# FP32 rows and adjacency blocks in layers 1 and 3 of a graph network, 14 dense tiles in layer 1 instead of 10

## The chip, the core and the metric

The kernel runs on one core of one Trainium2 chip. The metric is device time in microseconds from the start of the program to its end. Engines are called as in the profile: PE (TensorE), PEld (its weight loads), DVE (VectorE), ACT (ScalarE), POOL (GpSimd), SP (SyncE).

## What is computed

Three graph convolutions on 6250 nodes (49 tiles of 128, the last one short) and 100,000 edges sorted by destination, a self loop for each node, a residual and a layernorm:

```
deg = segment_sum(ones, dst) ; dinv = rsqrt(deg) ; norm = dinv[src] * dinv[dst]
h = x                                    # (6250, 256)
for W, b in ((W1, b1), (W2, b2), (W3, b3)):     # 256->512, 512->512, 512->256
    h = relu(segment_sum((h @ W)[src] * norm, dst) + b)
out = layernorm(x + h)
```

## The kernel before

Aggregation comes before the product in layer 1 (width 256), and after it in the others, so that tables of scaled rows with 256, 512 and 256 columns stand in device memory. A tile of 128 destination nodes is aggregated in one of two ways.

A gathered tile is a **window**: its edges fill up to 18 slots of 128 edges. POOL gathers the source rows of a slot with one indirect DMA (`window`, `gather`, L671), DVE makes the 0/1 matrices from slot to node (`prepare`, L892), and PE multiplies the two slot by slot into a PSUM bank (`slots`, `add_slot`, L1511 and L1515). DVE adds the tile's own rows (`take_sum`), ACT scales, PE transposes (`turn`, L1547), multiplies with W1 (`hidden`, L1555) and with the next weights (`product`, L1567), ACT writes `made` (`make`, L1289) and SP stores it into the next table (`store`, L493). The buffer of rows is single: a group of slots is gathered again when PE has used it.

A **dense tile** has its adjacency as 49 blocks of 128x128 counts. They are built on chip: DVE makes one-hots (`one_hots`), PE multiplies pairs of them (`build`, L1588) and ACT copies each pair into `made_tiles` (`keep_pairs`, L1325), eight pairs to a half tile. SP stores the tile in four pieces (`store_built`, L500), and `keep_pairs` waits for `tile_stored` before it writes into the same buffer again. The aggregation is then 49 block products with the layer's rows kept in SBUF (`dense_1`, L1612, in layer 1; `dense`, L1600, in layer 3, with blocks that ACT loads back, `load_blocks`, L1331).

Before the change the rows of dense tiles, and the gathered ones beside them, stand as three bf16 parts whose sum is the FP32 value (top, middle, low), in `parts` in SBUF and in `table_parts` in memory. Each accumulation is three bf16 matmuls. DVE makes the parts (`split_x` in layer 1, `split` in layer 2), SP stores them, and POOL waits for these stores before it gathers from them.

Order of the work. Layer 1: windows 0 to 8 by FP32 rows, then 10 **macros** of three windows (`PER`) and one dense tile each; the first and the last are written out, the others stand in a loop of two. In a macro the slots, the dense tile's blocks, the flows (turn, hidden, product) of the tiles ahead and the building of the next dense tile are interleaved on PE by their place in `ORDER`. Pairs are built in the last two windows of a macro, stores go out in its first two. Layer 2: 49 windows at width 512, with the other 14 dense tiles built beside. Layer 3: 25 windows and 24 dense tiles, one dense tile beside each window after window 0, in a loop of two.

## Time and profile before

| | us |
|---|---|
| median of 3 runs | 2496.0 (2494.5 to 2496.02) |
| the profiled execution | 2488.2, span 2486.4 |
| PE busy / POOL busy / DVE busy / ACT busy | 2271.8 / 1753.4 / 1027.0 / 521.7 |
| DMA | 568.24 MB, mean 229 GB/s |

A busy PE is not one at its peak, and matmul durations overlap: the spacing of starts is what a matmul costs in a row of them. An FP32 matmul is two records in the trace, each with a weight load of its own. A record's line names the helper that issued it.

### The profile page before, as it was taken

The numbers are of one execution on the slowest core, as the hardware profiler recorded it, in microseconds if no ns is written. First come the engines' busy times: TensorE is split into PE (matmuls) and PEld (weight loads), VectorE is DVE, ScalarE is ACT, GpSimd is POOL, SyncE is SP. The second block draws the span as 40 slices with busy tenths as digits, with TensorE's granted clock in tenths as the row PEclk, the third lists the DMA queues.
The fourth block names the chain that finished last, engine by engine and source line by source line (L and its number), as shares of the span: only waits on it lengthen the run. The fifth ranks groups of instructions, "written<-read, shape, count | busy, mean of one in ns | idle before, by whom it ended". The sixth has DMA issues, their size and how long they took to land.

```text
span 2486.4 us, 42327 instructions
## 1 busy us (share of the span) xinstructions
PE 2271.8 (91%) x13351; PEld 1562.8 (63%) x13352; DVE 1027.0 (41%) x1307; ACT 521.7 (21%) x1322; POOL 1753.4 (71%) x1837
## 2 busy tenths in 40 slices
PE   6977799898999998999999999999988799999998
PEld 6855577676777773444444444444444688888887
DVE  8877333233333313444444444444422233333332
ACT  6611223222222312222222222222211000000000
POOL 5177777777777756777777777777776776767674
PEclk9788999999999999999999999999999899999999
DMA  6335666666666656888888888888887888888784
GB/s 215 119 118 184 222 203 206 201 198 205 192 209 190 208 170 204 253 272 268 267 264 264 263 267 264 264 268 258 275 260 236 261 257 249 252 248 255 245 247 140
DMA packets 231550, 568.24 MB, mean 229 GB/s; under 512 B 39868, under 2 KB 95795, under 8 KB 231475
## 3 DMA queue, kind: packets, MB, share of 16 engines
q0 software_dynamic: 126752, 399.62, 54.6%
q1 hardware_dynamic: 88371, 126.81, 14.5%
q10 hardware_dynamic: 16352, 40.77, 4.9%
q8 instruction: 51, 0.84, 0.1%
q14 instruction: 24, 0.20, 0.0%
HBM read 476.69 MB, written 90.36 MB: 228 GB/s over the span
## 4 chain that ended last, share of the span: by engine, by line
PE 55%; POOL 16%; issue 13%; DMA 7%; POOLq 4%; DVE 3%; ACT 0%; ACTq 0%; DVEq 0%; SPq 0%
POOL rows L671 16%; PE ps_acc L1511 9%; PE ps_h L1600 8%; PE ps_T L1600 7%; PE ps_o L1567 6%; DMA rows<-table,idx 5%; PE ps_d L1612 5%; PE ps_acc L1515 5%; PE ps_d L1515 4%; PE ps_h L1555 3%; PE ps_d L1511 3%; POOLq L680 3%; PE ps_d L1469 2%; DMA rows<-table_parts,idx 1%; PE ps_e L1588 1%
## 5 line engine op out<-in xcount | busy, mean ns | idle before, releaser
L671 POOL DMA_INDIRECT rows<-table,idx x912 | 870.0, 954 | 300.9 <-issue 264.7
L671 POOL DMA_INDIRECT rows<-table_parts,idx x884 | 837.1, 947 | 324.0 <-issue 268.2
L892 DVE SCALAR_TENSOR_TENSOR sel<-ps_e,firsts,dstT 128x1152 f32<-128x1152 f32 (+1 forms) x222 | 314.7, 1418 | 684.9 <-PE ps_acc L1511 253.9
L1515 PE MATMUL ps_acc<-rows,sel 128*128 128x512 f32 (+2 forms) x1122 | 489.8, 568 | 82.8 <-DMA rows<-table,idx 55.5
L1515 PE MATMUL ps_d<-rows,sel 128*128 128x512 f32 (+1 forms) x850 | 413.3, 616 | 41.3 <-DMA rows<-table,idx 41.2
L1511 PE MATMUL ps_acc<-rows,sel 128*128 128x256 bf16 (+1 forms) x2196 | 360.1, 280 | 50.5 <-DMA rows<-table_parts,idx 21.7
L1515 PEld LDWEIGHTS ps_acc<-rows,sel 128*128 128x128 f32 x1122 | 209.2, 202 | 250.0 <-issue 149.3
L1511 PEld LDWEIGHTS ps_acc<-rows,sel 128*128 128x128 bf16 x2196 | 217.9, 100 | 93.9 <-issue 37.8
L1515 PEld LDWEIGHTS ps_d<-rows,sel 128*128 128x128 f32 x850 | 152.8, 195 | 196.4 <-issue 119.2
L1567 PE MATMUL ps_o<-w,hT 128*128 128x512 f32 (+1 forms) x784 | 269.2, 486 | 1.2 <-ACT hT L1272 1.2
L1612 PE MATMUL ps_d<-parts,made_tiles 128*128 128x256 bf16 x1470 | 229.2, 272 | 0.5 <-issue 0.4
L972 DVE TENSOR_TENSOR acc<-ps_acc,acc 128x256 f32<-128x256 f32 (+1 forms) x76 | 38.6, 508 | 456.4 <-PE ps_acc L1511 325.1
L1600 PE MATMUL ps_T<-parts,made_tiles 128*128 128x256 bf16 x1764 | 226.1, 273 | 0.2
L1600 PE MATMUL ps_h<-parts,made_tiles 128*128 128x256 bf16 x1764 | 225.6, 273 | 0.0
L1289 ACT ACTIVATE made<-ps_o,dinv 128x512 f32<-128x512 f32 (+1 forms) x98 | 56.8, 580 | 756.4 <-PE ps_o L1567 756.4
L1567 PEld LDWEIGHTS ps_o<-w,hT 128*128 128x128 f32 x784 | 145.7, 190 | 103.5 <-issue 92.5
L1600 PEld LDWEIGHTS ps_T<-parts,made_tiles 128*128 128x128 bf16 x1764 | 171.8, 98 | 22.7 <-issue 2.9
L1600 PEld LDWEIGHTS ps_h<-parts,made_tiles 128*128 128x128 bf16 x1764 | 172.6, 98 | 20.0
L1048 DVE TENSOR_TENSOR raw<-ps_e,lo 128x3136 bf16<-128x3136 f32 x48 | 163.9, 3415 | 0.0
L1612 PEld LDWEIGHTS ps_d<-parts,made_tiles 128*128 128x128 bf16 x1470 | 141.4, 98 | 31.9 <-issue 19.5
L1336 ACT ACTIVATE sd<-mv,eps 128x1 f32<-128x1 f32 x49 | 14.4, 294 | 532.9 <-DVE mv L983 532.9
L972 DVE TENSOR_TENSOR acc<-ps_d,acc 128x512 f32<-128x512 f32 (+1 forms) x37 | 22.4, 604 | 226.1 <-PE ps_d L1515 113.1
(190 smaller groups left out, 1902.8 us busy)
## 6 DMA issues: line engine op xcount, KB each, us to landing
built<-made_tiles SPq DMA_DIRECT2D x72, 384.0 KB
made_tiles<-built ACTq DMA_DIRECT2D x72, 384.0 KB
rows<-table,idx POOLq DMA_INDIRECT x912
rows<-table_parts,idx POOLq DMA_INDIRECT x884
table<-made SPq DMA_DIRECT2D x49, 256.0 KB
acc<-table SPq DMA_DIRECT2D x49, 256.0 KB
built<-made_tiles SPq DMA_DIRECT2D x24, 416.0 KB
made_tiles<-built ACTq DMA_DIRECT2D x24, 416.0 KB
```

What stands on the lines that cost most here:

```text
L671: pool.indirect_dma_start(out=to, out_offset=None, in_=its[0:nodes, :], in_offset=bass.IndirectOffsetOnAxis(ap=idx[:, of, k:k + 1], axis=0 ...
L680: pool.inc_swdge_sem([landed[g]], [16])
L892: v.scalar_tensor_tensor(to[:, k:k + FRONT, :], numbers.unsqueeze(1).broadcast_to([P, FRONT, P]), firsts[:, bass.ds(t, 1)], dstT[:, bass.d ...
L972: v.tensor_tensor(acc[:, 0:w], ps[:, 0:w], acc[:, 0:w], ALU.add).then_inc(sum_taken, 1)
L1048: v.tensor_tensor(hot_j, j_numbers.unsqueeze(1).broadcast_to([P, PER_HALF, QUADS]), lo[:, at].unsqueeze(2).broadcast_to([P, PER_HALF, QUAD ...
L1289: nc.scalar.activation(made[:, 0:w], ps_o[:, 0:w], ACT.Copy, scale=dinv[:, bass.ds(t, 1)]).then_inc(made_ready, 1)
L1511: ins = mm(to[:, 0:C], sel_parts[:, k, :], row[:, i * C:(i + 1) * C], start=start and i == 0, stop=stop and i == PARTS - 1)
L1515: return mm(to[:, 0:w], sel[:, k, :], rows_of[phase][:, k, 0:w] if first is None else first, start=start, stop=stop)
L1555: ins = mm(ps_h[:, m * P:(m + 1) * P], w1[:, k, m * P:(m + 1) * P], of[:, k * P:(k + 1) * P], start=(k == 0), stop=(k == KC - 1))
L1567: ins = mm(ps_o[:, 0:w], hT[:, m * P:(m + 1) * P], wt[:, m, :], start=(m == 0), stop=(m == KH - 1))
L1600: ins = mm(ps_dense[into], counts_of, parts[:, h, i, :], start=(h == 0 and i == 0), stop=(h == T - 1 and i == PARTS - 1))
L1612: ins = mm(ps_dense_1, making[of][:, h, :], parts[:, h, i, :], start=(h == 0 and i == 0), stop=(h == T - 1 and i == PARTS - 1))
```

## The change

`parts` becomes `whole`, one FP32 copy of the rows; `made_tiles` and the stored tiles `built` become FP32, so pieces of a tile double in bytes (768 or 832 KB). Every accumulation in layers 1 and 3 is one FP32 matmul. The splits on DVE, the tables of parts, their stores and the waits for them go. In layer 2 ACT's result goes straight into `whole` and SP stores it from there. Layer 1 has 14 dense tiles instead of 10 (10 instead of 14 are left to build in layer 2), so 35 windows instead of 39, and `PER` is 2: windows 0 to 6, then 14 macros of two windows and one dense tile. The blocks of a dense tile are cut 16 and 33 over the two windows.

```diff
-DENSE_1 = 10
+DENSE_1 = 14
 DENSE = 24
 QUAD = 4
-PARTS = 3
...
-    PER = 3
+    PER = 2
...
-
-        table_parts = [nc.dram_tensor("table0_parts", (T * P, PARTS * C), BF16).ap(), None,
-                       nc.dram_tensor("table2_parts", (T * P, PARTS * C), BF16).ap()]
...
-        built = nc.dram_tensor("built", (DENSE * P, T * P), BF16).ap()
+        built = nc.dram_tensor("built", (DENSE * P, T * P), F32).ap()
...
-        made_tiles = sb("made_tiles", [P, 2 * T * P], BF16)
+        made_tiles = sb("made_tiles", [P, 2 * T * P])
...
-        parts = sb("parts", [P, T, PARTS, C], BF16)
-        xs = parts[:, :, :, :].rearrange("p t i c -> p (t i c)")[:, 0:2 * T * C].bitcast(F32).rearrange(
-            "p (t c) -> p t c", c=C)
+        whole = sb("whole", [P, T, C])
+        xs = whole
...
-                        sp.dma_start(table[phase + 1][bass.ds(t * P, P), :], made[:, 0:w]).then_inc(stored, 16)
+                        its = made[:, 0:w]
+                        if phase == 1 and per == 1:
+                            its = whole[:, bass.ds(t, 1), :].rearrange("p a c -> p (a c)")
+                        sp.dma_start(table[phase + 1][bass.ds(t * P, P), :], its).then_inc(stored, 16)
...
-                    def store_parts(t):
-                        sp.wait_ge(part_ready, t + 1)
-                        sp.dma_start(table_parts[2][bass.ds(t * P, P), :],
-                                     parts[:, bass.ds(t, 1), :, :].rearrange("p a i c -> p (a i c)")).then_inc(parts_stored, 16)
...
-                        for t in range(2, len(X_DONE)):
-                            rows_and_store(t, t - 1)
-                            for u in range(X_DONE[t - 1], X_DONE[t]):
-                                store_x_parts(u)
...
-                        if phase == 2:
-                            pool.wait_ge(parts_stored, 16 * (T - 1))
                         pool.sem_inc(pool_step, 1)
-                        window(phase, nth_of_windows(phase, 0), WINDOWS[phase] % 2, None, LATE, phase == 2)
+                        window(phase, nth_of_windows(phase, 0), WINDOWS[phase] % 2, None, LATE)
                         pool.wait_ge(stored, 16 * T * phase)
-                        if phase == 2:
-                            pool.wait_ge(parts_stored, 16 * T)
                         pool.sem_inc(pool_step, 1)
...
-                        first_parts = True
-                        pool.wait_ge(x_parts_stored, 16 * len(X_UNITS))
...
-            def split_x(units):
-
-                for t, n, aside in units:
-                    whole = x_aside[:, t:t + n, :] if aside else xs[:, t:t + n, :]
-                    top, mid, low = (parts[:, t:t + n, i, :] for i in range(PARTS))
-                    step(v.tensor_copy(top, whole))
-                    step(v.scalar_tensor_tensor(ps_x[:, 0:n, :], whole, 1.0, top, ALU.mult, ALU.subtract))
-                    step(v.tensor_copy(mid, ps_x[:, 0:n, :]))
-                    step(v.tensor_tensor(low, ps_x[:, 0:n, :], mid, ALU.subtract))
-                    v_.sem_inc(x_split, 1)
...
-            def split(t):
-
-                v_.wait_ge(made_ready, nth(1, t) + 1)
-                top, mid, low = (parts[:, bass.ds(t, 1), i, :].rearrange("p a c -> p (a c)") for i in range(PARTS))
-                v.tensor_scalar(top, ps_o[:, 0:C], dinv[:, bass.ds(t, 1)], None, ALU.mult).then_inc(split_step, 1)
-                v_.wait_ge(split_step, 2 * t + 1)
-                v.scalar_tensor_tensor(ps_split, ps_o[:, 0:C], dinv[:, bass.ds(t, 1)], top,
-                                       ALU.mult, ALU.subtract).then_inc(o_split, 1)
-                v_.wait_ge(o_split, t + 2)
-                v.tensor_copy(mid, ps_split).then_inc(split_step, 1)
-                v_.wait_ge(split_step, 2 * t + 2)
-                v.tensor_tensor(low, ps_split, mid, ALU.subtract).then_inc(part_ready, 1)
 
...
-                act.wait_ge(dense_1_done, k + 1)
+                act.wait_ge(dense_piece, len(PIECES) * (k + 2))
...
-            def make(phase, t, s):
+            def make(phase, t, s, per=1):
                 w = WIDTH[phase + 1]
                 act.wait_ge(o_done, s + 1)
-                act.wait_ge(made_free, s + 1)
+                if phase == 1 and per == 1:
+                    to = whole[:, bass.ds(t, 1), :].rearrange("p a c -> p (a c)")
+                else:
+                    to = made[:, 0:w]
+                    act.wait_ge(made_free, s + 1)
                 act.sem_inc(act_step, 1)
-                nc.scalar.activation(made[:, 0:w], ps_o[:, 0:w], ACT.Copy, scale=dinv[:, bass.ds(t, 1)]).then_inc(made_ready, 1)
+                nc.scalar.activation(to, ps_o[:, 0:w], ACT.Copy, scale=dinv[:, bass.ds(t, 1)]).then_inc(made_ready, 1)
...
                             scale_dense(m - 1)
+                            if half is not None:
+                                keep_pairs(*half, range(0, PAIRS // 2))
                             keep_aggT(s, aggT[:, 0:C], 0)
+                            if half is not None:
+                                keep_pairs(*half, range(PAIRS // 2, PAIRS))
                             relus(s)
...
-            def add_slot(to, phase, k, first, in_parts, start, stop):
-                if in_parts:
-                    row = rows_parts[:, k, :] if first is None else first
-                    for i in range(PARTS):
-                        ins = mm(to[:, 0:C], sel_parts[:, k, :], row[:, i * C:(i + 1) * C], start=start and i == 0,
-                                 stop=stop and i == PARTS - 1)
-                    return ins
+            def add_slot(to, phase, k, first, start, stop):
                 w = WIDTH[phase]
                 return mm(to[:, 0:w], sel[:, k, :], rows_of[phase][:, k, 0:w] if first is None else first,
                           start=start, stop=stop)
...
-                    counts_of = blocks[into][:, h, :]
-                    for i in range(PARTS):
-                        ins = mm(ps_dense[into], counts_of, parts[:, h, i, :], start=(h == 0 and i == 0),
-                                 stop=(h == T - 1 and i == PARTS - 1))
+                    ins = mm(ps_dense[into], blocks[into][:, h, :], whole[:, h, :], start=(h == 0), stop=(h == T - 1))
...
-                        pe.wait_ge(x_parts, 1)
                         pe.wait_ge(dense_1_free, k + 1)
-                    for i in range(PARTS):
-                        ins = mm(ps_dense_1, making[of][:, h, :], parts[:, h, i, :], start=(h == 0 and i == 0),
-                                 stop=(h == T - 1 and i == PARTS - 1))
-                    if h == T - 1:
-                        ins.then_inc(dense_1_done, 1)
+                    ins = mm(ps_dense_1, making[of][:, h, :], whole[:, h, :], start=(h == 0), stop=(h == T - 1))
+                    if h in [hi_h - 1 for _, hi_h in PIECES]:
+                        ins.then_inc(dense_piece, 1)
...
-                DENSE_CUTS = [0, 11, 29, T]
+                DENSE_CUTS = [0, 16, T]
...
-                        steady(0, MACRO + PER * m + b, places, beside, s, in_parts=True, afresh=first and b == 0)
-
+                        steady(0, MACRO + PER * m + b, places, beside, s)
+
+                pe.wait_ge(x_scaled[0], 4)
```

How it moves instructions, at three places.

Layer 3's loop on PE, one slot and the blocks ahead of it, before (L1600 dense, L1511 slots):

```order
L1600 MATMUL ps_T<-parts,made_tiles 128x256 x9
L1526 REGISTER_ALU
L1511 MATMUL ps_d<-rows,sel 128x256 [waits landed1]
L1511 MATMUL ps_d<-rows,sel 128x256 x2
L1600 MATMUL ps_T<-parts,made_tiles 128x256 x9
L1511 MATMUL ps_d<-rows,sel 128x256 x3
L1600 MATMUL ps_T<-parts,made_tiles 128x256 x6
```

and in the changed kernel (L1492 dense, L1412 slots):

```order
L1492 MATMUL ps_T<-whole,made_tiles 128x256 x3
L1423 REGISTER_ALU
L1412 MATMUL ps_d<-rows,sel 128x256 [waits landed1]
L1492 MATMUL ps_T<-whole,made_tiles 128x256 x3
L1412 MATMUL ps_d<-rows,sel 128x256
L1492 MATMUL ps_T<-whole,made_tiles 128x256 x2
```

Each group of three bf16 matmuls has become one FP32 matmul.

ACT at the start of a macro in the loop of layer 1, first window, before (L1260, L1267 scale, L1277 copy of the transposed tile, L1272 relu):

```order
L1267 ISA [waits agg_ready,dense_1_done]
L1267 ACTIVATE post<-ps_d,dinv 128x256
L1268 REGISTER_ALU
L1277 ACTIVATE post<-ps_T 128x256 [waits agg_ready,turned]
L1272 ACTIVATE hT<-ps_h,b1T 128x128 [waits h_done]
L1272 ACTIVATE hT<-ps_h,b1T 128x128 x3
L1289 ACTIVATE made<-ps_o,dinv 128x512 [waits o_done,made_free]
L1277 ACTIVATE post<-ps_T 128x256 [waits turned]
L1272 ACTIVATE hT<-ps_h,b1T 128x128 [waits h_done]
L1272 ACTIVATE hT<-ps_h,b1T 128x128 x3
```

and changed (L1154, L1161 scale, L1223 copies of pairs into `made_tiles`, L1171 copy of the transposed tile):

```order
L1161 ACTIVATE post<-ps_d,dinv 128x256
L1162 REGISTER_ALU
L1218 ISA [waits agg_ready]
L1220 ISA [waits pair_built]
L1223 ACTIVATE made_tiles<-ps_e 128x49x8 [waits tile_stored0]
L1218 REGISTER_ALU
L1223 ACTIVATE made_tiles<-ps_l 128x49x8 [waits pair_built]
L1218 REGISTER_ALU
L1223 ACTIVATE made_tiles<-ps_e 128x49x8 [waits pair_built]
L1218 REGISTER_ALU
L1223 ACTIVATE made_tiles<-ps_l 128x49x8 [waits pair_built]
L1171 ACTIVATE post<-ps_T 128x256 [waits turned]
```

The copies of pairs, with the wait for `tile_stored0` at their head, have come from the second window of three into the first of two.

SP at the end of a macro in that loop and the start of the next, before (L488 own rows, L493 made rows, L500 pieces of a tile):

```order
L493 ISA [waits made_ready]
L493 DMA table<-made 128x512
L494 ISA
L500 ISA [waits stored,self_added]
L500 DMA built<-made_tiles 128x1536
L487 REGISTER_ALU
L488 ISA [waits acc_used]
L488 DMA acc<-table 128x256
L491 REGISTER_ALU
L493 ISA [waits made_ready]
L493 DMA table<-made 128x512
L494 ISA
```

and changed (L463, L471, L478 for the same):

```order
L471 ISA [waits made_ready]
L471 DMA table<-made 128x512
L472 ISA
L478 ISA [waits stored,self_added]
L478 DMA built<-made_tiles 128x1536
L462 ISA
L463 ISA [waits acc_used]
L463 DMA acc<-table 128x256
L476 REGISTER_ALU
L478 ISA [waits self_added]
L478 DMA built<-made_tiles 128x1664
```

The last piece of a tile is now the last thing that SP issues in a macro; the window that came after it is gone.

## Rows read from the trace of the kernel before

**Rows 1.** The page: busy time of each engine, share, instructions.

```profile
PE 2271.8 (91%) x13351; PEld 1562.8 (63%) x13352; DVE 1027.0 (41%) x1307; ACT 521.7 (21%) x1322; POOL 1753.4 (71%) x1837
```

**Rows 2.** Stretches by stage: layer 1 macros, layer 2, layer 3.

```profile
core 0: us, PE busy (x) PEld busy (x) DVE busy (x) ACT busy (x) POOL busy (x), PEclk, DMA share, GB/s
489.00:615.00 126.00, 117.86 (x872) 91.73 (x872) 42.77 (x36) 36.49 (x88) 91.74 (x98) 0.99 0.68 201
...
967.00:1575.00 608.00, 565.46 (x1724) 273.98 (x1723) 275.17 (x293) 144.60 (x346) 459.73 (x487) 0.97 0.84 263
...
1955.00:2475.00 520.00, 519.66 (x4746) 463.11 (x4744) 174.54 (x376) 13.84 (x47) 359.14 (x379) 1.00 0.79 242
```

**Rows 3.** Timeline of POOL in layer 1: start, us, what.

```profile
559.58 0.95 POOL L671 DMA_INDIRECT rows<-table_parts,idx  x1 [0.30 <-issue]
560.83 0.95 POOL L671 DMA_INDIRECT rows<-table_parts,idx  x1 [0.30 <-issue]
```

**Rows 4.** Timeline of PE in layer 3.

```profile
2060.97 2.13 PE L1600 MATMUL ps_T<-parts,made_tiles 128*128 128x256 bf16 x18
2062.94 0.49 PE L1511 MATMUL ps_d<-rows,sel 128*128 128x256 bf16 x3
```

**Rows 5.** Timeline of PE in the early windows of layer 1.

```profile
214.88 1.46 PE L1515 MATMUL ps_acc<-rows,sel 128*128 128x256 f32 x6
216.18 3.60 PE L1567 MATMUL ps_o<-w,hT 128*128 128x512 f32 x8
219.61 2.32 PE L1515 MATMUL ps_acc<-rows,sel 128*128 128x256 f32 x10
```

**Rows 6.** Timeline of PE in a macro of layer 1.

```profile
455.12 0.33 PE L1588 MATMUL ps_l<-raw 128*128 128x196 bf16 x2
455.30 0.49 PE L1612 MATMUL ps_d<-parts,made_tiles 128*128 128x256 bf16 x3
...
455.95 0.38 PE L1547 MATMUL ps_T<-ident,post 128*128 128x128 f32 x2
456.17 0.33 PE L1588 MATMUL ps_e<-raw 128*128 128x196 bf16 x2
...
458.47 1.95 PE L1555 MATMUL ps_h<-post,w 128*128 128x128 f32 x16
460.26 0.49 PE L1612 MATMUL ps_d<-parts,made_tiles 128*128 128x256 bf16 x3
```

**Rows 7.** Timeline at the start of window 7 of layer 1.

```profile
263.23 0.69 PE L1515 MATMUL ps_acc<-rows,sel 128*128 x2 [0.71 <-DVE acc L972]
```

**Rows 8.** Timeline around two stores in macros: PE after a product, SP.

```profile
361.72 0.49 PE L1612 MATMUL ps_d<-parts,made_tiles 128*128 128x256 bf16 x3
362.74 0.33 SPq L493 DMA_DIRECT2D table<-made  x1
...
380.58 0.34 SPq L493 DMA_DIRECT2D table<-made  x1
383.52 0.33 SPq L500 DMA_DIRECT2D built<-made_tiles  x1
```

**Rows 9.** DMA issues on the page: count, KB each, median us to landing.

```profile
table_parts<-parts SPq DMA_DIRECT2D x24, 384.0 KB, 4.6
...
table<-parts SPq DMA_DIRECT2D x7, 896.0 KB, 9.5
```

**Rows 10.** Timeline of PE at a jump back of layer 1's loop.

```profile
493.90 1.46 PE L1511 MATMUL ps_acc<-rows,sel 128*128 x6 [5.37 <-issue]
```

**Rows 11.** Timeline at the ends of layers 1 and 2.

```profile
924.22 0.42 DVE L972 TENSOR_TENSOR acc<-ps_acc,acc 128x256 f32<-128x256 f32 x1 [9.76 <-PE ps_acc L1511]
...
938.44 0.94 POOL L671 DMA_INDIRECT rows<-table,idx  x1 [22.51 <-DMA table<-made]
...
1927.07 0.94 POOL L671 DMA_INDIRECT rows<-table_parts,idx  x1 [5.39 <-issue]
```

**Rows 12.** L1515 from 967 to 1575 us: what PE waited for: us, times.

```profile
  DMA rows<-table,idx: 122.0, 78
```

More of the change, by code:

```diff
@@ L685, in window @@
                 pool.sem_inc(pool_step, 1)
-                if need is None or afresh:
-                    gather(phase, 0, of, nodes, in_parts)
+                if need is None:
+                    gather(phase, 0, of, nodes)
                 else:
-                    gather_if(need, phase, 0, of, SLOTS, in_parts)
+                    gather_if(need, phase, 0, of, SLOTS)
                 for g in range(1, USED + 1):
@@ L699, in window @@
                     if need is None or k < SURE:
-                        gather(phase, k, of, nodes, in_parts)
+                        gather(phase, k, of, nodes)
                     else:
-                        gather_if(need, phase, k, of, k, in_parts)
+                        gather_if(need, phase, k, of, k)
             pool.wait_ge(keys_out, 16)
@@ L1056, in one_window, with steady @@
             def one_window():
-                def steady(phase, t, odd, hots=None, whole=None, units=None, last=False, in_parts=False):
+                def steady(phase, t, odd, hots=None, complete=None, last=False):
                     n = nth_of_windows(phase, t)
@@ L1111, in macro @@
                         steady(0, MACRO + PER * m + b, (MACRO + PER * odd + b) % 2, hots,
-                               (m, place_of(m, True), of) if b == 0 else None, last=not build and b == PER - 1, in_parts=True)
+                               (m, place_of(m, True), of) if b == 0 else None, last=not build and b == PER - 1)
                 macro(0, 0, 0)
@@ L1119, in one_window, with six @@
                 to_next(0)
-                def six(i, first=False):
+                def six(i):
                     for b in range(6):
@@ L1128, in six @@
                                (q, place_of(q, False), u) if part == 2 else None)
-                        if not first or b > 0:
-                            split(t - 2)
-                six(0, True)
-                with v_.Fori(1, SIXES) as i:
+                with v_.Fori(0, SIXES) as i:
                     six(i)
@@ L1416, in two @@
                             if more:
-                                act.wait_ge(dense_piece, len(PIECES) * (j + into) + piece + 1)
+                                act.wait_ge(dense_piece, len(PIECES) * (DENSE_1 + j + into + 1) + piece + 1)
                                 load_blocks(j + into + 2, into, piece)
@@ L1516, in add_slot, with slots @@
                           start=start, stop=stop)
-            def slots(phase, n, ks, first, need=None, beside=None, ps=None, in_parts=False):
+            def slots(phase, n, ks, first, need=None, beside=None, ps=None):
                 to = ps_acc if ps is None else ps
```

152 lines of the change are left out of this document (45 added, 107 removed).

## The prediction, made before the changed kernel ran

> **What bounds the kernel now.** The page puts PE at 91% of the span and POOL at 71% [rows 1]; that average hides which stage is whose, so I read the stage table next: the busy time of each engine in stretches cut at the stages [rows 2]. POOL is busy at one rate in layers 1 and 2 (91.74 us in 126, 459.73 us in 608), and PE is busy 519.66 of 520 us in layer 3. POOL's own rows say what its rate is: a gather starts every 1.25 us, 0.95 us of instruction and 0.30 us between two [rows 3], whether a row of the table has 1, 1.5 or 2 KB. In the 126 us of two macros it issues 98, so a window takes 16.3 gathers, or 20.4 us. Layer 2 is therefore POOL's (487 gathers in 608 us, no gap). So is layer 1 with its macros of three windows: 49 gathers x 1.25 = 61.3 us of the 63 us that a macro takes, and PE's 117.86 us busy in 126 leave it close behind. Layer 3 is PE's: 520 us for 24 windows, 21.7 us each, at a granted clock of 1.00.
>
> The change makes PE's work longer and POOL's shorter, so PE's price of each piece decides. In layer 3 an accumulation in three bf16 parts runs 18 matmuls from 2060.97 to 2062.94, that is 0.109 us each and **0.328 us** for a row of 256 columns [rows 4]. The first windows of layer 1 do the same accumulation in FP32: 6 records from 214.88 to 216.18, where a matmul is two records, so **0.433 us** [rows 5]. That form is what the change uses everywhere. The difference is 0.105 us an accumulation. Weight loads lie under it (their rows are shorter, and the matmuls follow one another).
>
> **Part by part.**
>
> Layer 3, +166 us. 4746 matmul records in the 520 us are 1582 accumulations of three [rows 2]: 24 x 49 of the dense tiles and 16.9 a window of the gathered slots. PE has no gap there, so each one lengthens the end: 1582 x 0.105 = 166 us. A window then takes 65.9 x 0.433 = 28.5 us against POOL's 20.4, so shorter gathers (1 KB instead of 1.5 KB a row) buy nothing, and a block load twice as large spreads over more time.
>
> Layer 1, one macro. It is now two windows and one dense tile. On PE: slots 33.8 x 0.433 = 14.6; dense tile 49 x 0.433 = 21.2; three flows (two gathered tiles and a dense one), each two transposes 0.22, hidden 1.79 and product 3.43 [rows 6, 5], 16.3; 16 pairs built at 0.175, 2.8 [rows 6]; the wait for DVE's sum at a window's start, 0.7 [rows 7], a little less where a block stands ahead of it, 1.2. **56.1 us**. The same sum for a macro of before (50.7 slots and 49 blocks at 0.328, four flows, the pairs, three starts) gives 59.5 us against PE's 58.9 busy [rows 2], so the method holds. POOL needs 2 x 20.4 = 40.9 us: the macros pass from POOL to PE. Fourteen of them, less the pairs in the last (2.8) and the dense flow in the first (5.4): 777 us.
>
> Layer 1, the windows ahead. They shrink from 1-8 to 1-6 and stay POOL's; PE began window 7 at 263.2, after 0.71 us of waiting for DVE's sum [rows 7]. The x splits fall away on DVE, 8 windows with 4 instructions to a unit, but no gather waited for them, so they give nothing here.
>
> Layer 1, a wait that is new: 12 x 3.4 = 41 us. ACT may write a built pair into a buffer only when the tile stored from it has landed (`tile_stored`). Before, a macro had its stores in windows 0 and 1 and the next building began a window after, so a whole window lay between. Now the last piece goes out in window 1 and building starts in window 0 of the next macro. From the end of the product at place 13 to that piece: store of the made rows at 362.74, 1.0 us after the product's 361.72, and the piece 2.9 to 3.4 us behind a store [rows 8], together 4.2 us. To its landing: a piece has 768 KB now; the rows show 4.6 us for 384 KB and 9.5 us for 896 KB [rows 9]. I take 7, under the line between them because the 896 KB ones went out seven in a row. With the first pair's copy (0.7) that is 11.9 us after the product. PE meanwhile does 4 slots and 10 blocks (6.1), the window's start (0.8), three slots and two pairs (1.6), 8.5 us in all, and then stands at the third pair, and all slots behind it. 3.4 us, in the 12 macros that build into a used buffer. By the two ends, 1.0 and 5.9 us: 12 to 71 us.
>
> Layer 1, the jump back of PE's loop: 0, up to +27. Before, PE sat 5.37 us at each jump with nothing to wait for [rows 10]. The body had some 1740 matmuls and weight loads (872 and 872). Layer 3's loop of two windows has about 790 (4746 and 4744 in twelve turns) and shows no such gap; the new body has about 1100, nearer to the latter. If the gap stays, five jumps cost 27 us.
>
> The Trainium skill, page "Runtime: NRT & Kernel Launch", section "Instruction fetch mechanics", says that PE holds 2048 instructions and that a taken branch out of that window stalls. By it neither body would stall; the row of the jump shows 5.37 us all the same, so the page's bound is looser than this trace, and for the new body it agrees with 0.
>
> End of layer 1: 263.2 + 777 + 41 = 1081 us, against 924.2 before: **+157 us**. The tail to layer 2 (flows, last store, POOL's gather at 938.44 [rows 11]) is the same.
>
> Layer 2, +5 us, from 0 to +30. POOL's 49 windows stay. Four dense tiles fewer are built; a tile's stores are 3.1 MB instead of 1.6, the stores of parts (192 KB a window) go, and DVE's four split instructions go. The DMA share is 0.84 at 263 GB/s [rows 2] and rises by a twentieth while tiles are built. PE waits for gathers now (122 us in 608) [rows 12] while POOL keeps its pace, so part of a later landing is covered. If the doubled burst delayed POOL by 3 us a tile, it were 10 x 3.
>
> Layer 2 to 3, -5 us. POOL stood 5.39 us before its gather at 1927.07, for the store of parts [rows 11], which the changed kernel doesn't have; its gather could start some 5 us earlier. The first two dense tiles are 6.3 MB to load now, behind 22.5 us of window 0's gathers at 105 GB/s; the first half needs about 14 us at the rate of the row. No wait is counted.
>
> Sum: 157 + 5 - 5 + 166 = **+323 us**. On the profiled execution (2488.2 us, span 2486.4) that is 2811; the median of the three runs stands 7.8 us above it, so 2496 + 323 = 2819 us.
>
> **Rivals.**
>
> Store wait off the path. The piece lands before PE reaches the third pair. For it: DMA carries less a microsecond in a 56 us macro than in one of 63 with the same rows. Against: the margin of a window is gone by the order of instructions. 2819 - 41 = 2778 us.
>
> Jumps still stall: 2819 + 27 = 2846 us. For it, the one measured body above 1000; against, the shorter body of layer 3.
>
> Bursts delay gathers in layer 2: 2819 + 25 = 2844 us. For it, DMA share 0.84 and PE's waits for gathers; against, POOL's unbroken rate.
>
> The other side, not slower: in the dense loops FP32 runs no slower than three parts, because the 0.433 us of the early windows comes from their gathers and not from the matmuls. Macros then need 83 x 0.328 + 20.3 = 47.5 us, the end of layer 1 is 920 without the store wait, layer 3 is unchanged: 2496 - 4 + 0 = 2492 us. It decides only below 0.328 us an accumulation, a quarter less than 0.433. Against it: six records in a row with nothing between, and the 512-column product runs 8 records in 3.43 us, the same rate a column.
>
> **Chances.** Forecast (sum with the store wait anywhere in its bounds) 0.55; store wait absent 0.15; jumps stall 0.13; bursts in layer 2 0.12; not slower 0.01; the rest (an ACT chain that holds PE in the tighter macros, or PE idle that vanishes) 0.04. Range: 2778 less 8 for layer 2 and window starts, to 2819 + 30 + 27 + some of layer 2: 2770 to 2890 us. A measurement tells 0.2% (5 us) from no change. Slower 0.98, within 0.2% 0.01, faster 0.01.
>
> **What would show it.** Layer 3: PE without a gap, an FP32 record every 0.216 us, 28.5 us a window. Layer 1: macros of 56 to 60 us, POOL waiting for PE's slots instead of issuing every 1.25 us; a gap on PE ahead of a pair (`ps_e`, third of window 0) released by ACT if the store wait is real. Layer 2: POOL's rate as before. I would be wrong if POOL still showed no waits in layer 1, or if the macros ran far over 60 us because ACT's copies of pairs hold PE in window 0.

## The result and the profile after

The changed kernel takes 2793.18 us (median of 4 runs, 2791.74 to 2795.48) against 2495.25 us of the kernel before (4 runs, 2490.92 to 2496.02): **12.0% slower**, ratio 1.1199, interval 1.1179 to 1.1218. Forecast were 2819 us, from 2770 to 2890. The profiled execution took 2795.48 us, its span 2793.7.

The page, first as in [rows 1], then the stretches that answer to [rows 2] (two macros of layer 1, layer 2 while tiles are built, layer 3):

```profile
PE 2592.4 (93%) x11004; PEld 1820.6 (65%) x11005; DVE 865.4 (31%) x994; ACT 523.0 (19%) x1322; POOL 1692.1 (61%) x1772
```

```profile
core 0: us, PE busy (x) PEld busy (x) DVE busy (x) ACT busy (x) POOL busy (x), PEclk, DMA share, GB/s
370.00:484.80 114.80, 111.97 (x554) 87.11 (x553) 35.89 (x26) 31.10 (x74) 60.65 (x64) 1.00 0.45 148
1101.00:1709.00 608.00, 551.75 (x1680) 267.22 (x1679) 215.69 (x168) 141.44 (x339) 452.16 (x478) 0.97 0.84 275
2104.00:2783.00 679.00, 679.00 (x3147) 597.47 (x3145) 171.64 (x370) 13.83 (x47) 352.46 (x372) 1.00 0.63 199
```

POOL is busy 60.65 of 114.8 us in layer 1, where it was busy 91.74 of 126: the stage has passed to PE. Layer 3 is PE from end to end with fewer, longer records. Layer 2 has nearly POOL's rate of before (478 gathers in 608 us, 487 before). DVE's sums mark where a stage ends (`take_sum`, now L906): the last one of layer 1, the first and last of layer 2, the first and last of layer 3. The first of these answers to [rows 11].

```profile
1058.88 0.42 DVE L906 TENSOR_TENSOR acc<-ps_acc,acc 128x256 f32<-128x256 f32 x1 [14.65 <-PE ps_acc L1412]
...
1101.45 0.69 DVE L906 TENSOR_TENSOR acc<-ps_d,acc 128x512 f32<-128x512 f32 x1 [4.34 <-PE ps_d L1412]
...
2072.69 0.69 DVE L906 TENSOR_TENSOR acc<-ps_d,acc 128x512 f32<-128x512 f32 x1 [6.36 <-PE ps_d L1412]
2099.41 0.42 DVE L906 TENSOR_TENSOR acc<-ps_acc,acc 128x256 f32<-128x256 f32 x1 [14.81 <-PE ps_acc L1412]
...
2783.13 0.42 DVE L906 TENSOR_TENSOR acc<-ps_acc,acc 128x256 f32<-128x256 f32 x1 [20.44 <-PE ps_acc L1412]
```

The same five marks in every profiled kernel give the table to which the experiments refer (us, each stage from mark to mark):

| kernel | to last sum of layer 1 | to layer 2 | layer 2 | 2 to 3 | layer 3 |
|---|---|---|---|---|---|
| before | 924.2 | 42.9 | 961.0 | 27.0 | 520.6 |
| after | 1058.9 | 42.6 | 971.2 | 26.7 | 683.7 |
| price_bf16 | 949.4 | 42.8 | 971.1 | 24.9 | 543.6 |
| price_close | 934.1 | 42.5 | 971.0 | 25.1 | 520.9 |
| ten_tiles | 997.9 | 41.6 | 977.8 | 26.2 | 683.3 |
| half_bytes | 1053.6 | 41.2 | 961.4 | 22.6 | 683.4 |
| late_piece | 1080.4 | 42.5 | 970.7 | 25.9 | 684.1 |
| before_unrolled | 910.0 | 41.3 | 962.8 | 29.7 | 521.1 |

After against before: +134.7, -0.3, +10.2, -0.3, +163.1, in all +307.3, the difference of the two spans (2793.7 and 2486.4). The medians differ by 298: the profiled execution of before was a quick one (2488.2 of 2495), that of after was not. How far such a stage moves by itself show `after_again`, `long_loop`, `body_six` and `late_piece`, which have the changed kernel's code in layer 2 and behind it: 970.7 to 972.9 us for layer 2, 24.3 to 25.9 for the passage to layer 3, 683.4 to 684.1 for layer 3.

In layer 3 PE shows the form that the prediction took from the early windows. Timeline of PE there; the spacing of starts counts, 0.43 us for two records:

```profile
2400.90 0.59 PE L1412 MATMUL ps_d<-rows,sel 128*128 128x256 f32 x2
2401.34 1.46 PE L1492 MATMUL ps_T<-whole,made_tiles 128*128 128x256 f32 x6
2402.63 0.59 PE L1412 MATMUL ps_d<-rows,sel 128*128 128x256 f32 x2
```

In layer 1 the waits of 258 to 1059 us (released by: us in total, times, longest) say who waits for whom, POOL first, then PE:

```profile
POOL rows L625 <- PE ps_acc L1412: 231.0, 71, 8.8
...
PE ps_acc L1412 <- DVE acc L906: 16.4, 28, 0.8
PE ps_acc L1412 <- DMA rows<-table,idx: 3.8, 2, 2.8
PE ps_e L1482 <- ACT made_tiles L1223: 2.7, 12, 0.3
```

POOL, which in the macros of before issued a gather every 1.25 us [rows 3], now stands 231 us for slots that PE has yet to use. The last row is all the time for which PE stood at the third pair of a macro, the place that the prediction priced at 41 us: 12 times, 2.7 us. Not even that is the store's: ACT, which would have to wait for it, has no wait for a DMA in the same list. In the macro shown further below it starts the copies a little late behind two scalings (L1154, L1161). No wait of PE for "issue" stands in the list: the gap at the jump [rows 10] is gone.

### The profile page after: what moved, and what is told of

Its sections match the earlier page's. It is cut to its first block, busy times and chain, and to the rows that moved or that the text cites. A ratio compares the mean times of both kernels' runs of the same rounds, so it can differ in the third digit from the quotient of the medians.

```text
span 2793.7 us, 36762 instructions
## 1 busy us (share of the span) xinstructions
PE 2592.4 (93%) x11004; PEld 1820.6 (65%) x11005; DVE 865.4 (31%) x994; ACT 523.0 (19%) x1322; POOL 1692.1 (61%) x1772
## 4 chain that ended last, share of the span: by engine, by line
PE 65%; POOL 12%; issue 10%; DMA 6%; POOLq 3%; DVE 2%; ACT 0%; ACTq 0%; DVEq 0%
PE ps_acc L1412 15%; POOL rows L625 12%; PE ps_d L1501 10%; PE ps_T L1492 9%; PE ps_h L1492 9%; PE ps_d L1412 7%; PE ps_o L1461 7%; DMA rows<-table,idx 6%; PE ps_h L1452 3%; POOLq L634 2%; PE ps_d L1372 1%; PE ps_e L1482 1%; PE ps_l L1482 1%; DVE made_tiles L765 1%; POOLq L682 1%
## 5 line engine op out<-in xcount | busy, mean ns | idle before, releaser
L625 POOL DMA_INDIRECT rows<-table,idx x1731 | 1646.3, 951 | 987.4 <-issue 503.1
L1412 PE MATMUL ps_acc<-rows,sel 128*128 128x256 f32 (+2 forms) x2450 | 889.8, 469 | 106.0 <-DMA rows<-table,idx 79.7
L1412 PEld LDWEIGHTS ps_acc<-rows,sel 128*128 128x128 f32 x2450 | 452.5, 196 | 330.3 <-issue 165.6
L826 DVE SCALAR_TENSOR_TENSOR sel<-ps_e,firsts,dstT 128x1152 f32<-128x1152 f32 x214 | 303.3, 1418 | 915.7 <-PE ps_acc L1412 598.9
L1412 PE MATMUL ps_d<-rows,sel 128*128 128x512 f32 (+2 forms) x1260 | 531.1, 536 | 54.2 <-DMA rows<-table,idx 54.0
L1412 PEld LDWEIGHTS ps_d<-rows,sel 128*128 128x128 f32 x1260 | 230.2, 193 | 237.1 <-issue 127.8
L1501 PE MATMUL ps_d<-whole,made_tiles 128*128 128x256 f32 x1372 | 356.2, 381 | 0.0
L1492 PE MATMUL ps_T<-whole,made_tiles 128*128 128x256 f32 x1176 | 287.7, 379 | 0.0
L1492 PE MATMUL ps_h<-whole,made_tiles 128*128 128x256 f32 x1176 | 286.8, 379 | 0.0
L1501 PEld LDWEIGHTS ps_d<-whole,made_tiles 128*128 128x128 f32 x1372 | 248.5, 190 | 39.6 <-issue 13.9
L1492 PEld LDWEIGHTS ps_T<-whole,made_tiles 128*128 128x128 f32 x1176 | 223.9, 190 | 30.6
L1492 PEld LDWEIGHTS ps_h<-whole,made_tiles 128*128 128x128 f32 x1176 | 223.4, 190 | 30.4
L906 DVE TENSOR_TENSOR acc<-ps_acc,acc 128x256 f32<-128x256 f32 (+1 forms) x72 | 36.9, 513 | 630.6 <-PE ps_acc L1412 630.6
L1223 ACT ACTIVATE made_tiles<-ps_l 128x392 f32<-128x392 f32 x192 | 95.9, 500 | 126.6 <-PE ps_l L1482 99.8
L906 DVE TENSOR_TENSOR acc<-ps_d,acc 128x512 f32<-128x512 f32 (+1 forms) x37 | 22.3, 604 | 301.4 <-PE ps_d L1412 301.4
L1223 ACT ACTIVATE made_tiles<-ps_e 128x392 f32<-128x392 f32 x192 | 95.7, 499 | 63.7 <-PE ps_e L1482 51.6
```

What stands on the lines that cost most here:

```text
L625: pool.indirect_dma_start(out=to, out_offset=None, in_=its[0:nodes, :], in_offset=bass.IndirectOffsetOnAxis(ap=idx[:, of, k:k + 1], axis=0 ...
L826: v.scalar_tensor_tensor(to[:, k:k + FRONT, :], numbers.unsqueeze(1).broadcast_to([P, FRONT, P]), firsts[:, bass.ds(t, 1)], dstT[:, bass.d ...
L906: v.tensor_tensor(acc[:, 0:w], ps[:, 0:w], acc[:, 0:w], ALU.add).then_inc(sum_taken, 1)
L1223: nc.scalar.activation(making[of][:, :, at:at + 2 * QUAD].rearrange("p h (b d) -> p h b d", b=2), built_banks[g % 2][:, 0:2 * QUADS].rearr ...
L1412: return mm(to[:, 0:w], sel[:, k, :], rows_of[phase][:, k, 0:w] if first is None else first, start=start, stop=stop)
L1492: ins = mm(ps_dense[into], blocks[into][:, h, :], whole[:, h, :], start=(h == 0), stop=(h == T - 1))
```

## The experiments

**What FP32 costs by itself.** In `price_bf16` each FP32 accumulation of 256 columns is three bf16 matmuls on the upper halves of the same operands; tiles, bytes, buffers and order stay those of the changed kernel.

```diff
-                    ins = mm(ps_dense[into], blocks[into][:, h, :], whole[:, h, :], start=(h == 0), stop=(h == T - 1))
+                    for i in range(3):
+                        ins = mm(ps_dense[into], blocks[into][:, h, :].bitcast(BF16)[:, 1:2 * P:2],
+                                 whole[:, h, :].bitcast(BF16)[:, 1:2 * C:2], ...)
```

> The changed kernel with one thing put back: every accumulation of width 256 (layer 1's slots and dense blocks, layer 3's slots and dense blocks) is three bf16 matmuls on the upper halves of the same FP32 words. The middle and low parts are left out, so this is the price of three matmuls and not the sum. All DMAs, bytes, waits and the 14 tiles stay as in the changed kernel. Theory 1 (PE's price of an accumulation, 0.433 us against 0.328, makes the loss): layer 3 goes back from 683.7 to about 521 us and a macro of layer 1 from 57.4 to about 48.7 us, so 14 x 8.7 = 122 us; the whole about 2793 - 163 - 122 = 2508 us. Rival (the doubled bytes of tiles, or 14 tiles instead of 10, make it): the whole stays above 2700 us.

Measured: 2545.56 us (ratio to before 1.021, interval 1.0187 to 1.0234). The main verdict is plain, FP32 matmuls are most of the loss, but the run was 37 us slower than expected. Layer 3 shows where: PE without a gap in both, yet slower by the record than before ([rows 2]: 4746 records in 520 us, 109.6 ns).

```profile
1995.00:2525.00 530.00, 530.00 (x4637) 446.70 (x4635) 170.81 (x367) 13.54 (x46) 351.62 (x372) 1.00 0.79 254
```

That is 114.3 ns a record. Either the stand-in reads badly (every second bf16), or the larger block loads disturb PE. `price_close` tells them apart: the same three matmuls, but weights and moving rows are adjacent bf16 of the same block. (The slots are changed in the same way in both stand-ins, with `sel` for the block.)

```diff
-                        ins = mm(ps_dense[into], blocks[into][:, h, :].bitcast(BF16)[:, 1:2 * P:2],
-                                 whole[:, h, :].bitcast(BF16)[:, 1:2 * C:2], ...)
+                        ins = mm(ps_dense[into], blocks[into][:, h, :].bitcast(BF16)[:, 0:P],
+                                 blocks[into][:, h, :].bitcast(BF16)[:, 0:C], ...)
```

> As the run with three bf16 matmuls in place of an FP32 one of 256 columns, but both operands are read without a stride: the first 128 bf16 of the 0/1 matrix or block as weights, and 256 bf16 of the same tile as the moving rows (the accumulation leaves out the rows themselves, so its output is not the reference's). Theory: the 4.7 ns a matmul by which the first stand-in was slower in layer 3 than the kernel before (530 us for 4637 records, against 510 us for 4654) came from reading every second bf16; then layer 3 takes 21.7 us a window as before, the macros of layer 1 about 48.7 us instead of 49.8, and the time is 35 to 42 us below the first stand-in, about 2508 us. Rival: the spacing comes from the twice as large block loads in layer 3 (DMA into SBUF beside the reads of PE); then layer 3 stays at 22.6 us a window and the time within 5 us of 2546.

Measured: 2505.91 us (5 runs), 40 us less; layer 3 is 520.9 us, as before, with the larger loads still there. So the stride was the stand-in's own cost, and the loads cost PE nothing. Against the changed kernel measured beside it, `after_again` with 2792.76 us, **FP32 instead of three bf16 matmuls is worth 287 us**: 124.8 in layer 1 and 162.8 in layer 3 by the table. All else that the change does, larger tiles, four of them moved, splits and stores of parts gone, comes to +12 us (ratio to before 1.0048, interval 1.0032 to 1.0063). That small sum hides two larger ones. The kernel before loses 17.6 us at the jumps back of a loop, as `before_unrolled` shows below, and `price_close` has no such gaps; against `before_unrolled` (2476.14 us) all else costs 30 us, 24 of them in layer 1 and 8 in layer 2 by the table.

> The changed kernel unchanged, beside the others on the same chip, for differences of a few us. Expected 2793 us within 4 us.

**How many tiles.** `ten_tiles` is the changed kernel with 10 dense tiles in layer 1 again, in macros of three windows.

```diff
-DENSE_1 = 14
+DENSE_1 = 10
-    PER = 2
+    PER = 3
-                DENSE_CUTS = [0, 16, T]
+                DENSE_CUTS = [0, 11, 29, T]
```

> The changed kernel with 10 dense tiles in layer 1 and macros of three windows, as before the change; FP32 everywhere. Theory 1 (PE bounds the macros, so a dense tile costs PE more than the windows it saves are worth on POOL): a macro takes 50.9 slots and 49 blocks at 0.433, four flows 21.8, pairs 2.8, starts 2.3, together 70 us; ten of them end layer 1 at 299 + 692 = 991 us against 1058.9, so 68 us less, and the whole about 2727 us. Rival (14 tiles were a gain that FP32 hid, a window of POOL's 20.4 us each): 4 windows more, about 2793 + 80 = 2873 us.

Measured: 2737.57 us (ratio to before 1.0978, interval 1.0954 to 1.1001), 56 us under the changed kernel, where 66 were expected: 61.0 less in layer 1, 6.6 more in layer 2, where four more tiles are built. A tile taken from the windows costs PE 49 x 0.433 us of blocks and its pairs and saves 17 x 0.433 of slots: with PE as the bound that is a loss. At bf16 prices no run moves the four tiles alone. `price_close` ends layer 1 9.9 us after before and 24.1 us after `before_unrolled`, which like it has no gap at a jump; the larger tiles and the dropped splits are in these numbers too. So 14 tiles look like a loss at either price, and a larger one at PE's new price.

**Bytes.** `half_bytes` stores and loads only the first half of each piece of a tile; the rest of a tile in layer 3 is stale, so its output leaves out that part.

```diff
                         lo_h, hi_h = PIECES[piece]
+                        hi_h = (lo_h + hi_h) // 2
```

> The changed kernel with only the first half of each piece of a tile stored and loaded back; the other half of a block in layer 3 is what the buffer holds, so a part of the adjacency is left out there. PE's work is the same. If the bytes of tiles cost layer 2 its 10.3 us (971.2 against 961.0 us between its first and last sum) and the start of layer 3 the 5 us that the dropped wait should have given, then layer 2 takes about 961 us and window 0 of layer 3 ends 22 us after the last sum of layer 2 instead of 26.7; layer 3 behind it stays at 28.5 us a window. The whole is 12 to 15 us under 2793. Rival for layer 2 (something else than bytes, as the FP32 writes of ACT): no stage moves. Rival for layer 3 (the loads take part in its bound): its windows get shorter.

Measured: 2774.97 us (ratio to before 1.1135, interval 1.111 to 1.116), 18 us less. Layer 2 falls from 971.2 to 961.4, before's 961.0 exactly, and the passage from layer 2 to 3 from 26.7 to 22.6, while layer 3 doesn't move. Both are bytes: the stores of the pieces in layer 2, the loads of the first tiles in the passage. Two limits. That layer 2 meets before's time is in part chance, for before builds 14 tiles there and stores the parts as well; the 9.8 us are worth 1 us for each of the 10 tiles. And the passage takes 24.3 to 26.7 us in five profiled executions with full bytes, so it gained 1.7 to 4.1 us. Layer 1 was not expected to move and ended 5.3 us sooner, all of it before the end of its first macro (310.0 us against 315.3, and 313.6 to 313.8 in three other executions of the same code); from there on its macros take the same time to 0.1 us.

**The store wait.** `late_piece` puts a store of 768 KB, and the wait for it, ahead of a tile's last piece in the loop of layer 1.

```diff
                                 store(t - 1, flow_in(m, b))
+                                store_spare(m, of)
                                 store_built(*pieces[0:3], pieces[3] + 1)
```

> The changed kernel with the last piece of each tile in the loop of layer 1 sent about 4.5 us later: SP first stores the same piece to a spare tensor and waits for it. The wait for tile_stored was forecast at 3.4 us a macro and measured at next to nothing (the piece lands at about 488.8 where ACT asks for it at 490.0). If that is a margin of about 1.5 us behind the same mechanism, PE now stands 2 to 3.5 us before the third pair in 11 macros: 22 to 38 us more, about 2825 us, with idle time of PE put down to ACT's copies of pairs. Rival (the store was never near the path, because something else has slack for it): within 5 us of 2793.

Measured: 2819.41 us (ratio to before 1.1321, interval 1.1295 to 1.1348), 26 us more; of the stages only layer 1 grew, by 21.5 us. ACT now waits for the store, from 258 to 1080 us (us, times, longest):

```profile
ACT made_tiles L1232 <- DMA built<-made_tiles: 22.8, 11, 2.5
```

Timeline of PE, SP and ACT from a product's end to the third pair of the next macro:

```profile
484.65 1.03 PE L1510 MATMUL ps_d<-whole,made_tiles 128*128 128x256 f32 x4
...
485.83 0.33 SPq L473 DMA_DIRECT2D table<-made  x1
...
491.33 0.33 SPq L480 DMA_DIRECT2D built<-made_tiles  x1
...
494.99 0.50 ACT L1232 ACTIVATE made_tiles<-ps_e 128x392 f32<-128x392 f32 x1 [2.03 <-DMA built<-made_tiles]
...
495.54 0.34 PE L1491 MATMUL ps_e<-raw 128*128 128x196 bf16 x2 [1.87 <-ACT made_tiles L1232]
```

and in the changed kernel, a window's end and start:

```profile
481.67 1.03 PE L1501 MATMUL ps_d<-whole,made_tiles 128*128 128x256 f32 x4
...
482.85 0.33 SPq L471 DMA_DIRECT2D table<-made  x1
...
485.08 0.33 SPq L478 DMA_DIRECT2D built<-made_tiles  x1
...
488.69 0.69 PE L1412 MATMUL ps_acc<-rows,sel 128*128 x2 [0.81 <-DVE acc L906]
...
489.50 0.47 ACT L1161 ACTIVATE post<-ps_d,dinv 128x256 f32<-128x256 f32 x1 [0.36 <-ACT post L1154]
...
490.29 0.50 ACT L1223 ACTIVATE made_tiles<-ps_e 128x392 f32<-128x392 f32 x1 [0.30 <-PE ps_l L1482]
...
490.84 0.34 PE L1482 MATMUL ps_e<-raw 128*128 128x196 bf16 x2 [0.20 <-ACT made_tiles L1223]
```

The mechanism is real: with the piece issued 6.7 us after the product's end instead of 3.4, it lands at about 494.9, ACT is released by it, and PE stands 1.87 us at the third pair. In the changed kernel the piece lands near 488.8 (the 3.4 us of the next row behind 485.08 make 488.5, the packets of this piece end at 488.8), before ACT asks for the buffer at 490. There are 1 to 1.5 us of margin. DMA issues of the changed kernel with count, KB and median us to landing, first in two macros of layer 1 (370 to 484 us), then in layer 2 (1101 to 1709 us):

```profile
built<-made_tiles SPq DMA_DIRECT2D x6, 768.0 KB, 3.4
...
table<-made SPq DMA_DIRECT2D x6, 256.0 KB, 2.2
```

```profile
built<-made_tiles SPq DMA_DIRECT2D x28, 768.0 KB, 7.0
```

The same piece takes twice as long in layer 2, where the DMA share is 0.84 and not 0.45.

**The jump back.** Four kernels vary only how PE's loop over the macros of layer 1 is written. `before_unrolled` is the kernel before with the loop written out:

```diff
-                with pe.Fori(0, DENSE_1 // 2 - 1) as i:
+                for i in range(0, DENSE_1 // 2 - 1):
```

> The kernel before, with PE's loop over the macros of layer 1 written out (four turns of two macros, one after the other); the other engines keep their loops. Theory: the 5.37 us in which PE stood at each jump back belongs to the jump of a body of some 1740 matmuls and weight loads, so the three gaps of layer 1 (5.4, 5.5, 4.5 us) go. POOL needs 61.3 us of the 63 us that a macro takes, so most but not all of 15 us comes back: 8 to 15 us under the kernel before, about 2483 us. Rival: the gap is the price of instructions that PE has not run yet, jump or no jump; then the written-out code shows gaps in its run as well and the time is within 3 us of before, or longer.

Measured: 2476.14 us (5 runs) against 2493.69 us (10 runs) of before: ratio 0.9928, interval 0.9914 to 0.9941. It beats both kernels. The three gaps are gone, so the rival (code that PE has not run yet) falls, and POOL hardly waits for PE any more. Its waits from 492 to 855 us, where in the kernel before it stood 19.4 us for PE in three turns of the loop:

```profile
POOL rows L671 <- issue: 84.5, 277, 0.4
POOL rows L671 <- PE ps_acc L1511: 4.3, 14, 0.3
```

The gain of 17.6 us is a little larger than the gaps (15.4 us). PE's clock is low behind them, which fits the difference. In the kernel before, ahead of the gap and in the stretches behind it:

```profile
480.00:488.00 8.00, 8.00 (x52) 5.53 (x51) 0.00 (x0) 1.06 (x3) 5.96 (x7) 1.00 0.61 180
493.90:496.00 2.10, 2.10 (x10) 1.49 (x11) 1.13 (x1) 0.00 (x0) 0.49 (x1) 0.50 0.47 164
496.00:498.00 2.00, 2.00 (x17) 1.70 (x16) 0.28 (x1) 0.38 (x1) 1.40 (x2) 0.82 0.34 94
```

The granted clock is 0.50, the 1.2 GHz level, for the first 2.1 us, with 10 records where 19 would fit: by estimate some 1.3 us more for each gap, if the other two are like this one. Against it, where the gap was, the written-out code waits 0.8 us for DVE's sum. Then the changed kernel with longer bodies, four macros (`long_loop`) and six (`body_six`), and the second stand-in with four (`close_long`):

```diff
-                with pe.Fori(0, DENSE_1 // 2 - 1) as i:
-                    for u in range(2):
-                        macro(2 * i + u + 1, 1 - u)
+                with pe.Fori(0, (DENSE_1 - 2) // 4) as i:
+                    for u in range(4):
+                        macro(4 * i + u + 1, 1 - u % 2)
```

> The changed kernel, with PE's loop over the macros of layer 1 in three turns of four macros instead of six turns of two: a body of some 2200 matmul records and as many weight loads' worth, twice the present one. Theory: the length of the body decides whether PE stands at a jump; a body as long as this one shows a gap near 5.4 us at each of its two jumps back, PE is the bound there, so the time is 9 to 12 us over the changed kernel of the same call, about 2804 us. Rival: something else in the kernel before made the gap (a body that mixes windows of another kind); then no gap over 1.5 us and no change within 3 us.

> The changed kernel with PE's loop over the macros of layer 1 in two turns of six macros: 954 matmuls by the program in the body, above the 794 of the kernel before. Theory (number of instructions decides): one gap near 5.4 us at its one jump back, PE being the bound, so +5 us: about 2798 us. Rival: no gap over 1.5 us, 2793 us.

> The second stand-in (three bf16 matmuls, operands read without a stride) with PE's loop over the macros of layer 1 in three turns of four macros instead of six turns of two. The body has 1316 matmuls by the program, against 794 in the loop of the kernel before (which stood 5.4 us at a jump), 636 in the long loop of the changed kernel and 658 in the second stand-in (neither stood). Theory: the number of instructions in the body decides, where an FP32 matmul is one as a bf16 one is; then each of the two jumps back shows a gap near 5.4 us and the time is 8 to 12 us over the second stand-in (2506 us), about 2516. Rival: the gap of the kernel before comes from its form, not from the length; then no gap over 1.5 us and no change within 4 us.

Measured: `long_loop` 2793.24 us (ratio 1.1207, interval 1.1187 to 1.1227) and `body_six` 2793.96 (1.1209, 1.119 to 1.1227), both no different from the changed kernel; `close_long` 2515.92 (1.0101, 1.0077 to 1.0125), 10 us over `price_close` (1.0048, 1.0032 to 1.0063), as expected. PE at a jump in each, in this order:

```profile
545.42 0.69 PE L1412 MATMUL ps_acc<-rows,sel 128*128 x2 [1.89 <-issue]
```

```profile
660.30 0.69 PE L1412 MATMUL ps_acc<-rows,sel 128*128 x2 [1.62 <-issue]
```

```profile
501.60 0.80 PE L1416 MATMUL ps_acc<-sel 128*128 128x256 bf16 x3 [3.23 <-issue]
```

| kernel | matmuls and other instructions in the body | gaps at the jumps, us |
|---|---|---|
| after | 318 + 134 | none |
| price_close | 658 + 130 | none |
| long_loop | 636 + 264 | 1.9, 1.6 |
| before | 794 + 190 | 5.4, 5.5, 4.5 |
| body_six | 954 + 394 | 1.6 |
| close_long | 1316 + 256 | 3.2, 3.2 |

The counts are those of the program, most branches left out; an FP32 matmul counts once, with no weight load apart. Up to 788 instructions there is no gap, from 900 on there is one. That much of the theory holds, but its size was wrong: neither the length of the body nor the kind of matmul orders 1.6, 3.2 and 5.4 us, and what does stays open. (What was expected of `close_long` counts `long_loop` among the loops without a gap; its trace has two.) In `long_loop` the gaps hardly cost time: they stand where PE otherwise waits 0.8 us for DVE's sum, and the two macros behind them take 0.6 and 0.4 us more than the same ones in the changed kernel. In `close_long` those two take 4.3 and 1.5 us more than in `price_close`, 6 of its 10 us. The clock goes with the size: behind the 3.2 us of `close_long` it is 0.50, behind the 1.9 us of `long_loop` it stays at 1.00.

```profile
501.60:504.00 2.40, 2.40 (x13) 1.85 (x14) 1.42 (x1) 0.77 (x2) 0.79 (x1) 0.50 0.77 313
```

```profile
545.40:548.00 2.60, 2.58 (x16) 2.01 (x17) 1.42 (x1) 1.60 (x4) 0.94 (x1) 1.00 0.70 271
```

The Trainium skill, page "Runtime: NRT & Kernel Launch", section "Instruction fetch mechanics", gives PE room for 2048 instructions and lets a taken branch stall when its target isn't in the current window of two pages. The prediction read the window as the 2048; the page doesn't say it in so many words. The runs agree with the mechanism as to its direction, a long body stands and a short one doesn't. Counting a weight load with each matmul, `price_close` (1446) is free, `long_loop` (1536) and the kernel before (1778) are not. Counting each FP32 matmul as its two records with their loads, `price_close` has some 1600 and before some 2000, and `long_loop` over 2500. In both counts the kernel before stands below 2048, so the bound that these runs show is lower than the prediction's reading; how much lower hangs on the way of counting, which no run settles. That an instruction fetch is what PE waits for is not shown either: the trace shows only that it stands at the jump.

## Why the prediction was right, and its terms that were not

The loss was forecast at 323 us and came to 298. The bound and the price, 287 of it, were foreseen for the right reason. That the rest landed so near is partly luck: a wait of 41 us that did not come was set off by 23 us of longer macros and 10 us in layer 2 and behind it.

**Which engine becomes the bound, and the price of a matmul: right.** 0.433 us an accumulation against 0.328, read from six records in a gathered window [rows 5], was the price everywhere. Layer 3 was forecast at +166 and measured +163.1; a window takes 28.49 us where 28.5 was forecast (the difference of the two forms is 0.103 us and not 0.105). The comparison of `price_close` with `after_again` shows it as cause, 287 of the 298 us. The rival "not slower" fell with it: between blocks in SBUF, where nothing is gathered, a pair of records takes 0.43 us as well.

**The macros: right in kind, 23 us short.** Forecast 56.1 us, measured 57.4: 16 us over the twelve in the middle. The first, forecast at 50.7 us because it has no flow of a dense tile, took 56.8: PE waited 3.8 us for gathered rows in it. The last took 1 us more than forecast. Worked out over two macros from the starts of the records, slots, blocks and their waits take 38.3 us a macro (37.0 forecast); flows and pairs are as forecast. An FP32 group right behind a bf16 pair takes about 0.03 us more (four records 0.89 us from start to next start, against 0.86 to 0.87 elsewhere), and there are 16 pairs; the rest I can't assign. PE began the first macro 4 us sooner than the 263.2 us of [rows 7], at 259.1. The sum ahead of it moved by 3 us between profiled executions of kernels with the same code up to there (258.4 in the changed kernel, 255.2 in `long_loop`).

**The store wait: the step that failed.** "12 x 3.4 = 41 us" was nothing: PE stood 2.7 us at the third pairs, and ACT never for the store. Two sizes were wrong, the place and the mechanism right. The landing was taken as 7 us, between 4.6 us for 384 KB and 9.5 us for 896 KB [rows 9]; it was 3.4 us (3.7 in the macro shown). 7 us is what such a piece takes in layer 2. Both ends of the bound came from stores that went out in a row. The prediction allowed for that with the 896 KB ones, but not with the 384 KB ones: they are the stores of x's parts in layer 1, which SP issued two to six at a time (179 to 287 us), at a DMA share of 0.40 (130 to 200 us) and 0.64 (200 to 263 us). The two that went out first took 3.4 us, those of 200 to 263 us 4.7. A single piece behind a store that has landed is unlike either. The piece went out 2.2 us behind the store of the made rows, not 3.2, for that store landed in 2.2. Together that is over 4 us sooner; 3.4 of it were the wait, and the rest is margin, which `late_piece` used up. The rival "off the path" (2778 us) had this right and was given 0.15. Its 2778 us with the 23 us by which the macros came out longer, less the 4 us of the earlier start, are 2797.

**The jumps: right for the changed kernel, for a loose reason.** Its loop has no gap. The count that I compared, records, parts the loops with a gap from those without as well as the count of instructions does, but it doesn't give the size: `long_loop` has some 2200 records of matmuls and weight loads in a body, more than the 1740 of before, and stood only 1.9 us. The reading of before was incomplete as well: the 126 us of two macros were 120 us at POOL's pace and some 6 us of a jump; written out, two of them take 120 us.

**Layer 2: +10 where +5 was forecast**, within its 0 to 30. `half_bytes` shows that it is the doubled bytes, about 1 us a tile. POOL's rate hid most of the burst, as argued.

**Layer 2 to 3: -5 forecast, -0.3 measured** (-2.7 to -0.3 by the profiled executions of the same code). POOL's wait for the parts went, but PE waits for gathered rows here, as it did before (10.7 us, 1928 to 1956). PE from 2075 to 2100 us in the changed kernel:

```profile
PE ps_acc L1412 <- DMA rows<-table,idx: 6.7, 3, 4.3
```

The step "no wait is counted" failed: how soon the passage ends hangs on how soon these gathers land. The first dense tiles' loads, twice as large, share the DMA engines with them. The gathers that POOL issued from 2069 to 2092 us took a median of 4.2 us to land (6.3 in `after_again`); with the bytes halved they took 2.7, and 1.7 to 4.1 us of the passage came back. PE's granted clock is low here too: 0.66 from 2075 to 2100 us.

By stages the forecast's +323 stands against +307: -22 in layer 1 (41 too much for the wait, 23 too little for the macros with the 2.7 us in them, 4 too much for the start), +5, +5, -3. The other 10 us to the medians is how the two profiled executions stand to theirs.

## What to carry to other kernels

Price a change of number format by the spacing of records of the same form in the same kernel, and multiply by the count on the engine that will be the bound; that term alone was 287 of 298 us. When the price of a block rises, ask again how much work should be blocks: 14 tiles were wrong once PE was the bound, by 56 us. Take the landing of a transfer from a row with the same DMA share and as many transfers ahead of it in its queue, and look at the long loop bodies for time at their jump back: writing one loop out gave 0.7%.

## What the runs showed of the hardware

- Reading every second bf16, weights and moving rows both, made a matmul of 256 columns 114.3 ns instead of 109.6 (layer 3, PE without a gap); adjacent bf16 with the same DMA traffic gave the old 21.7 us a window back.
- Block loads into SBUF twice as large, beside a fully busy PE, cost PE nothing in layer 3 (520.9 and 520.6 us).
- A jump back of PE stood 1.6 to 5.5 us where the body had 900 instructions or more, and not at all at 788 and 452; in the 2.1 us behind a gap of 5.4 us and the 2.4 us behind one of 3.2 us the granted clock was 0.50, behind 1.9 us it was 1.00.
- A store of 768 KB landed in a median of 3.4 us at a DMA share of 0.45 and in 7.0 us at 0.84.
- Gathers of 128 KB landed in a median of 4.2 and 6.3 us beside loads of 768 KB, and in 2.7 us beside loads of 384 KB (passage to layer 3).
